# Second expert group by batches, with its outputs returned and normalised beside the tiles

## The edit

- The second group's tiles are ordered by batch of tokens (each expert's list is cut where the batches end, rounded to tiles), by a table of its own that is made among the first group's tiles. The count of tiles stays 159.
- Outputs of the second group return batch by batch among its tiles, are added, normalised (statistics on VectorE, scaling on ScalarE) and stored there; only the last batch is left for the end.
- ScalarE, not VectorE, takes the down products out of PSUM; it also issues the loads of the returning rows.
- The last batch's staging has eight buffers, loaded ahead of the weights.
- Tokens lie in DRAM so that one partition holds neighbouring tokens (x1, the returning pairs and the output are contiguous per partition over several tiles).
- In the attention phase batch 6 (`nb - 2`) is routed in earlier steps, the scatters of a batch are issued in two stretches of steps, and batch 0's values and second feature chunk are made earlier, behind fewer parameter loads.

```diff
+def routing_steps(b, nb):
+
+
+    if b == nb - 2:
+        return dict(norm=30, x1=42, scale=39, T=43, L=45, top=49, exp=53, route=54, choose=55, marks=56, R=58, ranks=59,
+                    sums=60, choices=64)
+    return dict(norm=30, x1=48, scale=43, T=48, L=50, top=55, exp=67, route=68, choose=69, marks=72, R=76, ranks=77,
+                sums=78, choices=84)
+
+
+def list_step(b, m, nb):
+
+    if b == nb - 2:
+        return SPB * nb + 4
+    if b == nb - 3 or m < LISTS * KC // 2:
+        return SPB * (b + 2) + 31 + m
+    return SPB * (b + 2) + 62 + m - LISTS * KC // 2
...
-        for c, at in enumerate((start - 56, start - 24)):
+        for c, at in enumerate((start - 56, start - (36 if b == 0 else 24))):
...
-            put(b_jobs, start - 7 + i, "V", b, i)
+            put(b_jobs, start + i - (46 if b == 0 else 7), "V", b, i)
...
-                for t in range(KC):
-                    pool_order.append((SPB * (b + 2) + 27 + 4 * t, "list", (b, t)))
+                for m in range(LISTS * KC):
+                    pool_order.append((list_step(b, m, nb), "list", (b, *divmod(m, LISTS))))
...
-            for dst, src in ((w_q, "w_q"), (bias, "bias"), (w_k, "w_k"), (consts, "consts"), (trig, "trig"), (w_v, "w_v"),
-                             (w_o, "w_o"), (bo_row, "bo_row"), (router, "router")):
+            for dst, src in ((w_q, "w_q"), (bias, "bias"), (w_k, "w_k")):
+                sp.dma_start(dst[:], dram[src][:]).then_inc(s_xt, 16)
+            for dst, src in ((trig, "trig"), (consts, "consts"), (w_v, "w_v"), (w_o, "w_o"), (bo_row, "bo_row"),
+                             (router, "router"), (scan, "scan")):
                 sp.dma_start(dst[:], dram[src][:]).then_inc(s_par, 16)
...
+    def fetches():
+
+
+        early = TT * 9 // 16
+        wanted = [(NT + 6 + (t * 6 // 5 if t < early else early * 6 // 5 + (t - early) * 11 // 5), 0, t) for t in range(TT)]
+        for b in range(nb - 1):
+            apart = 1 if b >= nb - 3 else 2
+            wanted += [(tiles_until(b) + 4 + apart * i, 1, b * KC + i) for i in range(KC)]
+        out = []
+        for n, g, t in sorted(wanted):
+            out.append((max([n] + [at + FETCH_LAG + 1 for at, _, _ in (out[-NF:][:1] if len(out) >= NF else [])]), g, t))
+        return out
+
...
-            for m in range(NBK):
-                load_stage(sp, m)
+            for t in range(KC):
+                load_stage(sp, t)
             for c in range(W0_FIRST):
                 load_weights(sp, 0, c)
                 load_down(sp, 0, c)
-            for m in range(NBK, KC):
-                load_stage(sp, m)
-            sp.wait_ge(s_owner, 1)
             for n in range(NXG):
                 load_rows(sp, n)
-            for m in range(KC, KC + NBK):
-                load_stage(sp, m)
             for n in range(N):
-                if n < KC - NBK:
-                    load_stage(sp, KC + NBK + n)
                 if n + NXG < N:
                     load_rows(sp, n + NXG)
                 if n in W0_AT:
                     load_weights(sp, 0, W0_FIRST + W0_AT.index(n))
                     load_down(sp, 0, W0_FIRST + W0_AT.index(n))
+                if n == W1_AT[0]:
+                    listed_all(sp, 1)
+                if n == W1_LAST:
+                    sp.wait_ge(s_spare, NG)
                 if n in W1_AT:
                     load_weights(sp, 1, W1_AT.index(n))
-                if n == W1_AT[-1] + 8:
+                if n == W1_LAST + 8:
                     load_down(sp, 1, 0)
-                if n == NT - NXG + 2:
+                if n == NT + 2:
                     sp.wait_ge(s_down, NT)
                     for c in range(1, WCHUNK):
                         load_down(sp, 1, c)
-            stored(sp, 1)
-            for t in range(TT):
-                load_last(sp, t)
+                for b in range(nb - 2):
+                    if n == min(scaled_at[b] + KC + 2, N - 1):
+                        write_out(sp, b, 0, KC)
+            sp.wait_ge(s_gu, N)
+            placed_until(sp, N)
+            for i in range(KC):
+                sp.dma_start(last[i], pair_rows(1, (nb - 1) * KC + i)).then_inc(s_last[i], 16)
 
...
+            def rows_out(n):
+                act.wait_ge(s_down, n + 1)
+                if n >= NY:
+                    placed(act, n - NY)
+                act.activation(y_rows[n % NY][:, :], ps_y[n % 2][:, 0:D], ACT.Copy).then_inc(s_yr, 1)
+
+            def load_x1(b):
+                act.wait_ge(s_gu, NT)
+                act.dma_start(acc[:, b * KC:(b + 1) * KC, :], dram["x1"][:, b * KC:(b + 1) * KC, :]).then_inc(s_acc[b], 16)
+
+            def load_pairs(j):
+                n, g, t = fetch[j]
+                if g == 0 and t == 0:
+                    placed_until(act, NT)
+                if g == 1 and t % KC == 0:
+                    placed_until(act, tiles_until(t // KC))
+                if j >= NF:
+                    act.wait_ge(s_add, TOPK * (j - NF + 1))
+                act.dma_start(pairs[j % NF][:, :, :], pair_rows(g, t)).then_inc(s_pair[j % NF], 16)
+
+            def finish(b, i):
+                if i == 0:
+                    act.wait_ge(s_scales, b + 1)
+                t = b * KC + i
+                act.activation(acc[:, t, :], acc[:, t, :], ACT.Identity, bias=shift2[:, b % 2, i:i + 1],
+                               scale=rstd2[:, b % 2, i:i + 1]).then_inc(s_fin, 1)
+
+            def weigh(i):
+                act.wait_ge(s_last[i], 16)
+                act.activation(last[i][:, 1, :], last[i][:, 1, :], ACT.Copy,
+                               scale=keep["weight"][:, 1, 1, (nb - 1) * KC + i:(nb - 1) * KC + i + 1]).then_inc(s_half, 1)
+
+            finishing = [(b, i) for b in range(nb - 1) for i in range(KC)]
+            done = 0
+            for n in range(-1, N + 2):
...
+                if n >= 2:
+                    rows_out(n - 2)
...
+                for b in range(nb):
+                    if n == max(NT, fetched_at(0, b * KC) - 4):
+                        load_x1(b)
+                for j, (at, _, _) in enumerate(fetch):
+                    if at == n:
+                        load_pairs(j)
+                if done < len(finishing) and n < N and n >= scaled_at[finishing[done][0]] + finishing[done][1]:
+                    finish(*finishing[done])
+                    done += 1
+            for b, i in finishing[done:]:
+                finish(b, i)
+            write_out(act, nb - 2, 0, KC)
+            for i in range(KC):
+                weigh(i)
+            for i in range(KC):
+                finish(nb - 1, i)
+                if i % (KC // 2) == KC // 2 - 1:
+                    write_out(act, nb - 1, i + 1 - KC // 2, KC // 2)
+            act.wait_ge(s_out, 16 * (nb + 1))
 
...
-                if 2 <= n:
-                    m = n - 2
-                    vec.wait_ge(s_down, m + 1)
-                    if m >= NY:
-                        placed(vec, m - NY)
-                    vec.tensor_copy(y_rows[m % NY][:, :], ps_y[m % 2][:, 0:D]).then_inc(s_yr, 1)
...
+            def add_pairs(j):
+                _, g, t = fetch[j]
+                vec.wait_ge(s_pair[j % NF], 16 * (j // NF + 1))
+                if g == 0 and t % KC == 0:
+                    vec.wait_ge(s_acc[t // KC], 16)
+                if g == 1:
+                    vec.wait_ge(s_add, TOPK * (fetch_no[(0, t)] + 1))
                 for kk in range(TOPK):
                     if kk:
-                        vec.wait_ge(s_add, TOPK * t + kk)
-                    vec.scalar_tensor_tensor(acc[:, t, :], back[t % NBK][:, kk, 0:D], keep["weight"][:, kk, 0, t:t + 1], acc[:, t, :],
+                        vec.wait_ge(s_add, TOPK * j + kk)
+                    vec.scalar_tensor_tensor(acc[:, t, :], pairs[j % NF][:, kk, :], keep["weight"][:, kk, g, t:t + 1], acc[:, t, :],
                                              ALU.mult, ALU.add).then_inc(s_add, 1)
-
-            for n in range(N + 2):
-                tile_work(n)
-                for t in backs_at(n - ADD_LAG):
-                    add_first(t)
 
...
+            table_of_second = tile_table(1)
+            table_next = MAKE_FROM
+            to_sum, making = [], []
+            for n in range(N + FETCH_LAG + 1):
+                if n < N + 1:
+                    tile_work(n)
+                if table_next is not None and n >= table_next:
+                    table_next = next(table_of_second, None)
+                for t in to_sum:
+                    statistics(t, TOPK * (fetch_no[(1, t)] + 1))
+                    if t % KC == KC - 1:
+                        making.append(scales(t // KC))
+                to_sum = []
+                for _ in range(3):
+                    if making and next(making[0], making) is making:
+                        making.pop(0)
+                for j, (at, g, t) in enumerate(fetch):
+                    if at + FETCH_LAG == n:
+                        add_pairs(j)
+                        if g:
```

(126 more changed lines are left out.)

437 lines of the change are left out of this document (227 added, 210 removed).

## The computation

```
x = layernorm(x + attention(x))            # 8 batches x 1024 tokens x 256, 16 heads of 16
x = layernorm(x + (moe0(x) + moe1(x)) / 2) # two groups of experts over all 8192 tokens

moe: scores = softmax(x @ router)          # 32 experts, the best 2 of each token
     y = (silu(x_e @ wg[e]) * (x_e @ wu[e])) @ wd[e]     # 256 -> 128 -> 256, per expert e
     out[token] += score * y               # both choices of the token
```

## The kernel as it stood

| | us |
|---|---|
| median of three runs | 2734.49 |
| lowest, highest | 2728.92, 2782.34 |
| profiled execution, its span | 2749.05, 2747.2 |

### Profiler output for the unedited kernel

The page is one execution under the profiler, slowest core; times in us unless marked ns, Lnnn a source line. Parts: engine busy times, 40 slices in busy tenths (PEclk is TensorE's granted clock), DMA queues, the critical chain, the costliest instruction groups (busy, mean ns, idle before and its releaser), DMA issues. The chain is left out here.

```text
span 2747.2 us, 44206 instructions
## 1 busy us (share of the span) xinstructions
PE 2283.7 (83%) x12531; PEld 1149.5 (42%) x12531; DVE 1877.7 (68%) x3693; ACT 1526.6 (56%) x3206; POOL 1090.0 (40%) x963
## 2 busy tenths in 40 slices
PE   2999999999999999999999989983059998999900
PEld 1433333433433433433433333322037776777700
DVE  2988878888779778788778879512315544666766
ACT  0277777767676766766767757750013333333344
POOL 2221230343443444444335342325445554555543
PEclk7899999999999999999989989965579999999955
DMA  4423432533444444443543542223466645788782
GB/s 124 107 44 87 126 79 66 128 83 109 143 105 113 131 111 120 132 123 90 145 124 76 141 130 58 73 65 111 156 228 208 230 148 170 229 238 245 233 293 88
DMA packets 205593, 371.48 MB, mean 135 GB/s; under 512 B 31984, under 2 KB 145136, under 8 KB 201136
## 3 DMA queue, kind: packets, MB, share of 16 engines
q1 hardware_dynamic: 142864, 259.69, 34.7%
q0 software_dynamic: 27552, 75.40, 7.7%
q10 hardware_dynamic: 34944, 33.56, 4.1%
HBM read 206.62 MB, written 135.69 MB: 125 GB/s over the span
## 5 line engine op out<-in xcount | busy, mean ns | idle before, releaser
L939 DVE TENSOR_REDUCE maxima_sb<-ps_a 128x1 f32<-128x1024 f32 x1024 | 1227.1, 1219 | 311.8 <-PE ps_a L694 301.8
L570 ACT ACTIVATE probs_sb<-ps_b 128x512 f32<-128x512 f32 x2048 | 1093.6, 599 | 432.4 <-PE ps_b L684 425.3
L694 PE MATMUL ps_a<-k_stack_sb,q_stack_sb 48*128 48x512 f32 x2048 | 747.9, 457 | 110.9 <-DVE maxima_sb L939 66.6
L684 PE MATMUL ps_b<-q_stack_sb,k_stack_sb 50*128 50x512 f32 x2048 | 789.3, 466 | 12.7 <-issue 7.1
L694 PEld LDWEIGHTS ps_a<-k_stack_sb,q_stack_sb 48*128 48x128 f32 x2048 | 317.5, 192 | 712.3 <-DVE maxima_sb L939 379.6
L712 PE MATMUL ps_o<-probs_sb,v_sb_sb 128*32 128x512 f32 x4096 | 571.0, 631 | 12.7 <-ACT o_raw_sb L578 11.9
L1217 POOL DMA_INDIRECT y_dram<-y_rows_sb,spot_sb x318 | 304.9, 959 | 293.5 <-DVE y_rows_sb L1469 283.4
L684 PEld LDWEIGHTS ps_b<-q_stack_sb,k_stack_sb 50*128 50x128 f32 x2048 | 325.9, 190 | 111.2 <-ACT probs_sb L570 72.6
L1321 PE MATMUL ps_g<-w_gu_sb,x_cols_sb 128*128 x1272 | 357.5, 404 | 6.1 <-issue 2.9
L106 POOL DMA_INDIRECT rows_dram<-stage_sb,listed_sb x224 | 216.6, 967 | 335.9 <-PE ps_o L712 307.1
L1249 ACT ACTIVATE x_cols_sb<-ps_x 128x256 f32<-128x256 f32 x318 | 121.9, 383 | 255.9 <-issue 125.4
(11 more groups left out here) (158 smaller groups left out, 2071.2 us busy)
## 6 DMA issues: line engine op xcount, KB each, us to landing
x_rows_sb<-rows_dram SPq DMA_DIRECT2D x318, 128.5 KB
swapped_sb<-feat_qk_sb SPq DMA_DIRECT2D x64, 256.0 KB
parts_dram<-parts_q_sb SPq DMA_DIRECT2D x16, 1024.0 KB
parts_dram<-parts_k_sb SPq DMA_DIRECT2D x16, 1024.0 KB
q_stack_sb<-parts_dram SPq DMA_DIRECT2D x64, 256.0 KB
k_stack_sb<-parts_dram SPq DMA_DIRECT2D x64, 256.0 KB
w_gu_sb<-w_gu SPq DMA_DIRECT2D x8, 2048.0 KB, 20.2
back_sb<-y_dram ACTq DMA_DIRECT2D x64, 256.0 KB
```

The lines of the kernel that those rows point to most:

```text
L570: act.activation(probs[t % NPR][:, j, :], src[:, :], ACT.Exp, scale=float(DH) ** -0.5).then_inc(s_bdrain, 1)
L684: pe.matmul(out[:, :], k_stack[u % NSTK][lo:lo + XROWS, jj, kc * P:(kc + 1) * P].bitcast(F32R), q_stack[u % NSTK][lo:lo + XROWS, jj, qh * ...
L694: ins = pe.matmul(out[:, kh, :], q_stack[u % NSTK][lo:lo + ROWS, jj, qt * P:(qt + 1) * P].bitcast(F32R), k_stack[u % NSTK][lo:lo + ROWS, j ...
L939: vec.tensor_reduce(maxima[u % 2][:, 1 - k, i:i + 1], src[:, :, :].rearrange("p a q -> p (a q)"), AX.X, ALU.max).then_inc(s_adrain, 1)
```

## Forecast, written ahead of the run

TensorE was taken to set the expert phase's pace, with an idle tail of about 130 us after it. Terms 100 + 46 + 15 + 8 - 13 = 156 us off 2734 gave about 2580; predicted 2582 us, range 2545 to 2635.

## Measured

Change in run time: -4.7%.

The changed kernel takes 2609.9 us (median of 4 runs, 2601.0 to 2631.8), the kernel before 2751.7 beside it; the ratio is 0.953, with a 95% interval of 0.943 to 0.963. Runs of one kernel differ by up to 2% here (medians are of all runs; the ratios leave out those over 1.5% above the kernel's fastest), so the two profiled executions (2747.2 and 2630.0 us) are compared stage by stage, by the starts of instructions in the trace. The profiled execution of the changed kernel is the slowest of its four.

A forecast was written before the change was run, and what follows sets the result against it.

The forecast's parts named there:

- Tail, 100 us: After the last expert tile: seven of eight batches move beside the tiles, one of about 30 us stays; 100 us off.
- Start, 8 us: At the kernel's start: a shorter start takes about 8 us off.
- The second group's pace, 13 us slower: Where both groups' outputs return among the tiles: small stalls, adding 13 us.
- 10 us won at the change of group: Between the first and second group's tiles: a wait of 8.9 us falls or shrinks, counted as 10 us off.
- the prediction's way to the other side: Second group: saturated DMA queues and VectorE's waits hold TensorE, 2.9 us per tile for 1.8, time about 2755; slower 0.01.
- 15 us for the earlier routing of batch 6: From the last attention step to the last batch's routing: routing batch 6 earlier takes about 15 us off.
- 16 for a staging load that landed behind the weights: Before the tiles: the wait of 12.9 us for a staging load falls or shrinks, counted as 16 us off.
- 20 for held row loads: Before the tiles: row loads held behind the second group's listing, 12.2 us for the last, and SyncE's wait; 20 us off.

## Afterwards

### Why the time fell, and where the prediction held and missed

The main cause of the measured outcome is the overlap of the second group's returns, norm and stores with its own tiles. The tail after the last tile's gate activation fell from 133.1 to 32.3 us, 100.8 of the 117.2 us between the two profiled executions. With those returns moved back behind the last tile, and everything else as in the changed kernel, the tail was 130.9 us again and the kernel took 2701 us in place of 2610.

The prediction was 2582 us, from 156 us off; the median fell to 2609.9, inside its range of 2545 to 2635. The tail was forecast rightly in mechanism and size; what was forecast between attention and the tiles was not won, and two effects of like size were not foreseen. Its terms:

- **Tail, 100 us.** Measured 100.8. Before the change, VectorE and ScalarE went through one cycle of 15.2 us after another, batch by batch, while TensorE did nothing; one batch is left of that, as forecast.
- **Start, 8 us.** Measured 8.9.
- **The second group's pace, 13 us slower, less 10 us won at the change of group.** Measured 7.7 us slower in all, where the terms give 3. The pace was forecast well: the last 142 tiles took 12.5 us more. VectorE stood at 69.8 of 80 us there and DMA at 0.94 with 313 GB/s, and without the returns among them the whole group took 295.0 us, for 306.8. At the change of group only 5 of the 10 us were won. The wait was forecast to go, but the row load that ends it takes 14.0 us to land in place of 8.9. The copies moved to ScalarE matter less than the returns: given back to VectorE, the group took 318.6 us, against 306.8 to 314.4 in the kernels with them on ScalarE. That the returns would slow each tile of the group from 1.8 to 2.9 us, the prediction's way to the other side, did not come: a tile took 1.93 us, for 1.88 before.
- **Between attention and the steady run of tiles, 15 + 16 + 20 us.** This is the step that failed. Terms of 15 us for the earlier routing of batch 6, 16 for a staging load that landed behind the weights and 20 for held row loads stand against 4.3 us measured. Two of its mechanisms were there: from normalising by the denominators to the first norm's scaling the time fell from 33.6 to 20.5 us (with batch 6 routed at its old steps it was 32.9 again), and the sixteen scatters of batch 7 took 20.5 us in place of 33.3. But the change also put the staging loads of batch 6 ahead of the last attention output in SyncE's queue, which works in order, and the output waited there from 1827 to 1860 us. The distance from the last attention matmul to the first tile went from 161.2 to 162.8 us. With the staging loads put behind the output's moves it was 143.2 us, 18.0 less than before the change, where 31 were forecast; the median was 2591.6, a gain that the noise of the runs would not settle alone. With the old routing steps, where the output does not wait either, it was 157.9: the early routing is worth the 15 us forecast for it once the queue is free. In the changed kernel the router's part took 19.8 us in place of 30.9, but only where the delay had let batch 6's scatters go ahead of it; with the delay gone it was 34.0. The prediction had read the diff's steps for GpSimd and VectorE, and not asked what SyncE would stand in. The 20 us for row loads came to 5.9, the first group's gain. From 1990 to 2020 us, while the expert weights come, DMA is busy 0.88 at 336 GB/s and TensorE 20 of 30 us. That the traffic is what is waited for, now that the row loads' holds are gone, is likely but was not isolated.
- **Not in the sum: the listing in two stretches.** The prediction gave the middle of attention no term. From first to last maxima reduction it took 1655.8 us for 1696.6. The two stretches put alone into the kernel before gave 1657.5 us, and a median of 2708.6 for 2741.4 (ratio 0.988, 0.980 to 0.997); taken out of the changed kernel together with the early routing of batch 6, attention went back to 1689.4. This is the second cause of the outcome. Near the end of the third to seventh batches of the kernel before, one step in which five scatters left together took 6.8 us, for 3.4 with the two stretches. What held it is not settled: scatters released in groups of four, of which at most three left in one step, did not bring it back.
- **Not in the sum: the end of attention,** 29.9 us longer in the profiled pair, 118.7 for 88.8. It goes with the moment at which TensorE's granted clock falls, told below. Two other kernels whose attention is that of the changed kernel, instruction for instruction, took 92.4 and 98.5 us, so most of it is not the change's but chance of the profiled execution.

The forecast was near because two omissions of like size, 41 us won in attention and 30 us lost at its end, and a missed gain of 47 us (51 forecast, 4.3 measured) left 39 us between the forecast of 156 us and the 117 of the profiled pair. That the omissions nearly cancelled is luck.

### What to carry to other kernels

A tail that repeats one cycle for each batch on an idle engine can be worth nearly its whole length once the work before it is sorted so that batches finish early; check the engines that take it on. Here VectorE at 69.8 of 80 us and DMA at 0.94 beside a TensorE that sets the pace cost 12.5 us, for 100.8 won. When jobs move earlier, write down for every in-order queue, the DMA-issuing one too, what stands behind a load that waits for a buffer: here eight loads held a finished output for 33 us, and putting them behind it took 19.6 us off the distance to the first tile. Compare long kernels stage by stage between several profiles before giving a stage's difference to a change.

### What the runs showed of the hardware

The matmuls for the maxima stop 26 steps before attention's end. In every profiled execution TensorE's granted clock then falls from full speed to one half (2.4 to 1.2 GHz), at a point that is not the same from one to the next, and TensorE paces what is left: it is busy 113 of 118.7 us in the changed kernel. The clock fell 8 us after the last maxima reduction there, 20 us after it in the one with the old routing and listing steps, 41 with the staging loads behind the output, 54 in the kernel before and 61 in that kernel with only the scatters in two stretches; the stretch took 118.7, 110.6, 98.5, 88.8 and 85.0 us, so the earlier the fall, the longer the stretch. The matmuls of the values show it too: in the changed kernel they take 0.59 to 0.62 us each up to the fall and 1.06 from there on. The stretches, of the changed kernel and of the kernel before, with the mean granted clock in the third column from the end:

```profile
1706.70:1825.40 118.70, 113.18 (x379) 37.73 (x380) 15.46 (x77) 63.32 (x122) 37.92 (x45) 0.54 0.20 65
```

```profile
1756.40:1845.20 88.80, 82.90 (x372) 27.50 (x376) 9.01 (x67) 61.70 (x122) 25.93 (x28) 0.80 0.22 72
```

By the Trainium skill's page "TensorE: Matmul & The Clock Gate", section "Part 1: The HAM clock gate", a hardware monitor sets the clock, to half or to full rate, by how busy the array has recently been. The trace agrees in the two levels (0.5 and 1.0 in the records). It also shows the fall to the lower one in a stream that has a matmul running nearly all the time (83 of 88.8 us and 113 of 118.7), though fewer in each step than before.
